# Attention scores with dense queries as weights and zero-filled key blocks as the streamed operand

### What is the reference?

```python
xn = layer_norm(x, norm_w, norm_b)
q = (xn @ q_w + q_b).reshape(Bx, Tx, H, -1)
k = (xn @ k_w + k_b).reshape(Bx, Tx, H, -1)
att = jnp.einsum('bnhl,bmhl->bnmh', q, k)
att = att + (1.0 - mask) * -1000000.0          # mask: [B, 1, T, 1]
att = jax.nn.softmax(att, axis=2)
v = ((xn @ v_w + v_b) * src_mask[:, :, None]).reshape(Bx, Tx, H, -1)
y = jnp.einsum('bnmh,bmhl->bnhl', att, v).reshape(Bx, Tx, Dx)
e = jax.nn.silu(emb) @ emb_w + emb_b
scale, shift = jnp.split(e[:, None, :], 2, axis=2)
h = layer_norm(y, sb_norm_w, sb_norm_b) * (1.0 + scale) + shift
return x + (jax.nn.silu(h) @ out_w + out_b)
```

### What was edited?

Queries and keys change places. VectorE now writes k twice with one head's rows zero (`k_blocks`), ScalarE copies q as it is (`q_rows`), and a score product takes 32 x 64 of dense q as weights and streams 128 columns: the 64 keys of one head and the 64 keys of the other. The lower and upper 64 partitions of a bank now belong to two batches, not to two heads. The mask bias is laid out to match, one batch in each half of the partitions, loaded by two transfers where there was one. The order of the k and q projections and of their weights changes with it, and the weights of q and k are cut into runs of 32 channels. The core of the diff:

```diff
-    Q, K, V = 0, 1, 2
+    K, Q, V = 0, 1, 2
...
-        mask_bias = sb("mask_bias", [P, B, N])
+        mask_bias = sb("mask_bias", [P, NU * NT, N])
...
-        q_blocks = sb("q_blocks", [P, C * UB, 2, N])
-        k_rows = sb("k_rows", [P, C, UT])
+        k_blocks = sb("k_blocks", [P, C * UB, 2, N])
+        q_rows = sb("q_rows", [P, C, UT])
...
-                sp.dma_start(mask_bias[:, first * UB:end * UB, :].rearrange("p b n -> p (b n)"),
-                             mask_flat[first * UT:end * UT].partition_broadcast(P)).then_inc(mask_bias_loaded, 16)
+                for b2 in range(2):
+                    sp.dma_start(mask_bias[64 * b2:64 * b2 + 64, first * NT:end * NT, :],
+                                 mask_halves[b2, first * NT:end * NT, :].partition_broadcast(64))\
+                        .then_inc(mask_bias_loaded, 16)
...
-            def evacuate_k(u, k_ps=proj[1]):
+            def evacuate_q(u, q_ps=proj[1]):
...
-                    probs_T[:, b // 2, :, (b % 2) * N:(b % 2 + 1) * N],
-                    s_bank[b].rearrange("p (j n) -> p j n", j=J), ACT.Exp).then_inc(exp_done, 1)
+                    probs_T[:, b // 2, (b % 2) * 4:(b % 2 + 1) * 4, :],
+                    s_bank[b].rearrange("p (j n) -> p j n", j=4), ACT.Exp).then_inc(exp_done, 1)
...
-            def place_q(u, q_ps=proj[0]):
+            def place_k(u, k_ps=proj[0]):
...
-                    scores[:, b, :, :].rearrange("p (x g) m -> p x g m", g=C),
-                    s_all[:, :].rearrange("p (x b g m) -> p b x g m", x=HG, b=UB, g=C)[:, b, :, :, :],
-                    mask_bias[:, bass.ds(u * UB + b, 1), :].rearrange("p (o q) m -> p o q m", q=1)
-                    .broadcast_to((P, HG, C, N)),
+                    scores[:, b, :, :].rearrange("p (x r) m -> p x r m", x=2),
+                    s_all[:, :].rearrange("p (x t r m) -> p t x r m", x=HG, t=NT, m=N)[:, b // 2, 2 * (b % 2):2 * (b % 2) + 2],
+                    mask_bias[:, bass.ds(u * NT + b // 2, 1), :].rearrange("p (o q) m -> p o q m", q=1)
+                    .broadcast_to((P, 2, 4, N)),
                     ALU.add).then_inc(masked_done, 1)
...
-                for b in range(UB):
+                for t in range(NT):
                     for g in range(C):
                         for x in range(HG):
                             rows = slice(32 * x, 32 * x + 32)
-                            at = (b * C + g) * N
-                            for h2 in range(2):
+                            at = (t * C + g) * P
+                            for b2 in range(2):
+                                b = 2 * t + b2
                                 last = nc.tensor.matmul(
-                                    s_bank[x][64 * h2:64 * h2 + 64, at:at + N], q_blocks[rows, g * UB + b, h2, :],
-                                    k_rows[rows, g, b * N:(b + 1) * N], start=True, stop=True)
+                                    s_bank[x][64 * b2:64 * b2 + 64, at:at + P], q_rows[rows, g, b * N:(b + 1) * N],
+                                    k_blocks[rows, g * UB + b, :, :], start=True, stop=True)
...
+                    project_k(u + 1)
                     project_q(u + 1)
-                    project_k(u + 1)
```

More of the change, by code:

```diff
@@ L76, in cond_self_attention_kernel @@
     mask_row = mask.rearrange("(t b) n -> t (b n)", b=2)
-    mask_flat = mask.rearrange("b n -> (b n)")
+    mask_halves = mask.rearrange("(t b) n -> b t n", b=2)
     ctx = ExitStack()
@@ L156, in cond_self_attention_kernel, with by_heads, cut @@
             "p (w c d) -> p w c d", w=3, c=C)
-        w_raw_heads = w_raw.rearrange("p n c (y a l) -> p n c a y l", a=2, l=L)
-        bias_raw_heads = bias_raw.rearrange("p n (y a l) -> p n a y l", a=2, l=L)
         w_full = scores[:, :, :, :].rearrange("p b j m -> p (b j m)")[:, 0:3 * C * D].rearrange(
             "p (w c d) -> p w c d", w=3, c=C)
-        w_full_heads = w_full.rearrange("p n c (a y l) -> p n c a y l", a=2, l=L)
+        def by_heads(n, w):
+            return w.rearrange("p (y a l) -> p a y l", a=2, l=L) if n == V else \
+                w.rearrange("p (x g r) -> p g x r", g=C, r=2 * L)
+        def cut(n, w):
+            return w.rearrange("p (a y l) -> p a y l", a=2, l=L) if n == V else \
+                w.rearrange("p (g x r) -> p g x r", g=C, r=2 * L)
         cond_sb = h_half[:, :, :, :].rearrange("p c b n -> p (c b n)")
@@ L184, in cond_self_attention_kernel @@
         mod_loaded = sem("mod_loaded")
-        w_loaded = [sem(f"{n}_w_loaded") for n in "qkv"]
+        w_loaded = [sem(f"{n}_w_loaded") for n in "kqv"]
         qkv_b_loaded = sem("qkv_b_loaded")
@@ L225, in cond_self_attention_kernel @@
         xT_done = sem("xT_done")
+        k_done = sem("k_done")
         q_done = sem("q_done")
-        k_done = sem("k_done")
         v_done = sem("v_done")
@@ L235, in cond_self_attention_kernel @@
         zT_hi_ready = sem("zT_hi_ready")
-        k_ready = sem("k_ready")
+        q_ready = sem("q_ready")
         v_staged = sem("v_staged")
@@ L248, in cond_self_attention_kernel @@
         zT_lo_ready = sem("zT_lo_ready")
-        q_ready = sem("q_ready")
+        k_ready = sem("k_ready")
         masked_done = sem("masked_done")
@@ L316, in load_mask_bias @@
                 if part > 0:
-                    sp.wait_ge(mask_bias_loaded, part * 16)
-                sp.dma_start(mask_bias[:, first * UB:end * UB, :].rearrange("p b n -> p (b n)"),
-                             mask_flat[first * UT:end * UT].partition_broadcast(P)).then_inc(mask_bias_loaded, 16)
+                    sp.wait_ge(mask_bias_loaded, part * 32)
+                for b2 in range(2):
+                    sp.dma_start(mask_bias[64 * b2:64 * b2 + 64, first * NT:end * NT, :],
+                                 mask_halves[b2, first * NT:end * NT, :].partition_broadcast(64))\
+                        .then_inc(mask_bias_loaded, 16)
             load(0, 0, 0)
@@ L323, in load_weights @@
                 sp.dma_start(w_raw[:, n, :, :], w.rearrange("(c k) n -> k c n", k=P)).then_inc(w_loaded[n], 16)
+            load_weights(K, k_w)
             load_weights(Q, q_w)
-            load_weights(K, k_w)
-            for n, v in enumerate((q_b, k_b, v_b)):
+            for n, v in enumerate((k_b, q_b, v_b)):
                 sp.dma_start(bias_raw[:, n, :], v.rearrange("(o n) -> o n", o=1)).then_inc(qkv_b_loaded, 16)
@@ L498, in scale_weights @@
                 act.wait_ge(w_loaded[n], 16)
-                nc.scalar.activation(w_full_heads[:, n, c], w_raw_heads[:, n, c], ACT.Copy,
+                nc.scalar.activation(cut(n, w_full[:, n, c, :]), by_heads(n, w_raw[:, n, c, :]), ACT.Copy,
                                      scale=norm_w_col[:, c:c + 1]).then_inc(w_scaled, 1)
@@ L519, in evacuate_zT @@
                                      ACT.Copy, bias=SHIFT).then_inc(zT_hi_ready, 1)
-            def evacuate_k(u, k_ps=proj[1]):
-                act.wait_ge(k_done, u + 1)
+            def evacuate_q(u, q_ps=proj[1]):
+                act.wait_ge(q_done, u + 1)
                 if since(u, 1):
                     act.wait_ge(s_done, u)
-                nc.scalar.activation(k_rows[:, :, :], k_ps[:, :].rearrange("p (g n) -> p g n", g=C), ACT.Copy)\
-                    .then_inc(k_ready, 1)
+                nc.scalar.activation(q_rows[:, :, :], q_ps[:, :].rearrange("p (g n) -> p g n", g=C), ACT.Copy)\
+                    .then_inc(q_ready, 1)
             def stage_v(u, p, v_ps=proj[0]):
@@ L579, in evacuate_embedding @@
                 last.then_inc(emb_ready, 1)
+            scale_weights(K, 0)
+            scale_weights(K, 1)
             scale_weights(Q, 0)
+            norm_x(0)
             scale_weights(Q, 1)
-            scale_weights(K, 0)
-            norm_x(0)
-            scale_weights(K, 1)
             evacuate_zT(0)
+            round_weights(K)
             round_weights(Q)
-            round_weights(K)
             norm_x(1)
             scale_weights(V, 0)
-            evacuate_k(0, first_proj[K])
+            evacuate_q(0, first_proj[Q])
             scale_weights(V, 1)
@@ L625, in iteration @@
                 if is_unit(u + 1):
-                    evacuate_k(u + 1)
+                    evacuate_q(u + 1)
                 if is_unit(u):
@@ L710, in _ @@
                 AX.XY, ALU.add).then_inc(head_rows_ready, 1)
-            full_weights(Q)
+            full_weights(K)
             norm_x_stats(1, 1)
@@ L722, in _ @@
             evacuate_zT(0)
-            weights_low(Q)
-            full_weights(K)
+            weights_low(K)
+            full_weights(Q)
             norm_x_mean(1)
             norm_x_variance(1)
-            weights_low(K)
+            weights_low(Q)
             dve.wait_ge(head_rows_ready, 1)
@@ L736, in form_mask_bias @@
             def form_mask_bias(u):
-                dve.wait_ge(mask_bias_loaded, (u + 2) * 8)
-                part = mask_bias[:, bass.ds(u * UB, MASK_UNITS * UB), :]
+                dve.wait_ge(mask_bias_loaded, (u + 2) * 16)
```

(45 more changed lines are left out.)

### What did one profiled run look like?

One profiled execution on the slowest core, in us unless ns is written; L12 is line 12 of the kernel. 1 busy time (PEld: TensorE's weight loads), 2 busy tenths in 40 slices (PEclk: granted clock), 3 DMA queues, 4 the chain that ended last, 5 costly groups with the idle time before them and its releaser, 6 DMA issues.

```text
span 439.0 us, 21815 instructions
## 1 busy us (share of the span) xinstructions
PE 417.4 (95%) x8525; PEld 395.3 (90%) x8525; DVE 378.7 (86%) x1030; ACT 318.2 (72%) x721; POOL 274.9 (63%) x333
## 2 busy tenths in 40 slices
PE   8879989998999999999999999999999999999874
PEld 6679879898999999999999999999999999999763
DVE  4688889886899999999999999999999999999741
ACT  4544687774877777878787777787878777777662
POOL 3144566764567676776666767667676676776741
PEclk9999999996999999999999999999999999999886
DMA  7422221222222223232322222232322221112211
GB/s 226 173 64 64 52 76 53 56 73 73 66 75 69 74 60 97 73 97 73 90 66 63 81 65 73 73 97 73 97 73 60 83 65 51 34 52 53 53 48 48
DMA packets 40189, 32.86 MB, mean 75 GB/s; under 512 B 3471, under 2 KB 37470, under 8 KB 40158
## 3 DMA queue, kind: packets, MB, share of 16 engines
q1 hardware_dynamic: 40150, 32.43, 26.4%
q10 hardware_dynamic: 8, 0.00, 0.0%
HBM read 15.12 MB, written 8.39 MB: 54 GB/s over the span
## 4 chain that ended last, share of the span: by engine, by line
PE 88%; DVE 4%; issue 4%; ACT 2%; POOL 2%; POOLq 0%; ACTq 0%; DVEq 0%
PE proj L962 21%; PE av_ps L1022 14%; PE s_all L1010 12%; PE s_all L1001 11%; PE proj L986 10%; PE proj L1052 10%; PE proj L954 4%; PE proj L1035 3%; PE proj L1059 1%; DVE scores L795 1%; POOL scores L407 1%; PE proj L1111 1%; DVE score_max L805 1%; ACT h_half L557 1%; PE s_all L962 0%
## 5 line engine op out<-in xcount | busy, mean ns | idle before, releaser
L407 POOL TENSOR_TENSOR scores<-scores,score_max 128x512 f32<-128x512 f32 x128 | 133.6, 1044 | 57.0 <-DVE score_max L805 56.8
L795 DVE TENSOR_TENSOR scores<-s_all,mask_bias 128x512 f32<-128x512 f32 x128 | 84.8, 683 | 24.8 <-PE s_all L1001 20.0
L805 DVE TENSOR_REDUCE score_max<-scores 128x8 f32<-128x512 f32 x128 | 87.1, 681 | 2.2
L557 ACT ACTIVATE h_half<-proj,shift,gain 128x64 f32<-128x64 f32 x256 | 79.1, 415 | 4.4 <-PE proj L1035 2.4
L546 ACT ACTIVATE probs_T<-s_all 128x512 f32<-128x512 f32 x128 | 69.7, 599 | 3.8 <-PE s_all L1010 3.4
L1022 PEld LDWEIGHTS av_ps<-v_blocks,probs_T 128*64 128x64 f32 x2048 | 64.3, 140 | 7.4 <-issue 7.3
L1010 PE MATMUL s_all<-ident,scores 128*128 128x128 f32 x512 | 68.0, 276 | 3.0 <-DVE scores L795 2.2
L1022 PE MATMUL av_ps<-v_blocks,probs_T 128*64 128x34 f32 x2048 | 68.4, 227 | 1.5 <-issue 1.4
L1010 PEld LDWEIGHTS s_all<-ident,scores 128*128 128x128 f32 x512 | 57.9, 142 | 4.2 <-POOL scores L407 4.2
L415 POOL TENSOR_TENSOR h_lo<-h_silu,h_hi 128x512 fp32r<-128x512 f32 x32 | 40.8, 1275 | 31.2 <-ACT h_hi L567 31.2
L400 POOL TENSOR_TENSOR ln_rstd<-ln_var,minus_half 128x2 f32<-128x2 f32 x32 | 23.5, 736 | 55.0 <-DVE ln_var L844 55.0
(11 more groups left out here) (101 smaller groups left out, 856.4 us busy)
## 6 DMA issues: line engine op xcount, KB each, us to landing
v_blocks<-v_stage SPq DMA_DIRECT2D x128, 68.0 KB, 2.1
x_all<-in_x SPq DMA_DIRECT2D x32, 256.0 KB, 3.8
out_dram<-x_all SPq DMA_DIRECT2D x32, 256.0 KB, 2.2
mask_bias<-in_mask_BxS_ff SPq DMA_DIRECT2D x16, 256.0 KB, 3.9
w_emb<-in_L_cond_emb_w SPq DMA_DIRECT2D x1, 1024.0 KB, 7.8
probs_T<-in_L_cond_q_w SPq DMA_DIRECT2D x1, 256.0 KB, 2.9
probs_T<-in_L_cond_k_w SPq DMA_DIRECT2D x1, 256.0 KB, 3.7
probs_T<-in_L_cond_v_w SPq DMA_DIRECT2D x1, 256.0 KB, 4.1
```

The source lines that it names most:

```text
L407: pool.tensor_tensor(scores[:, b, :, :], scores[:, b, :, :], score_max[:, b, :].rearrange("p (j o) -> p j o", o=1).broadcast_to((P, J, N)) ...
L557: last = nc.scalar.activation(h_half[:, c, b, :], y_ps[:, c * UT + b * N:c * UT + (b + 1) * N], ACT.Identity, scale=gain[:, c, bass.ds(u * ...
L795: nc.vector.tensor_tensor(scores[:, b, :, :].rearrange("p (x g) m -> p x g m", g=C), s_all[:, :].rearrange("p (x b g m) -> p b x g m", x=H ...
L805: nc.vector.tensor_reduce(score_max[:, b, :], scores[:, b, :, :], AX.X, ALU.max)\
```

### What were the times without the change?

| | before |
|---|---|
| time, median of 3 runs | 438.29 us (436.3 to 438.7) |
| the profiled execution's own time | 440.77 us |
| its span, first to last instruction | 439.0 us |
| TensorE products, busy | 417.4 us (95% of the span) |
| TensorE weight loads, busy | 395.3 us (90%) |
| VectorE busy | 378.7 us (86%) |
| ScalarE busy | 318.2 us (72%) |
| GpSimd busy | 274.9 us (63%) |
| TensorE's share of the chain that ended last | 88% |
| mean granted TensorE clock | 0.974 |

### What happened to the run time?

New time over old: 0.965, so faster.

The kernel after takes 422.4 us (422.3 to 424.7), the kernel before beside it 438.5 us (436.3 to 439.5). The ratio is 0.965, with a 95% interval of 0.960 to 0.970: faster by 16 us.

What follows compares the result with a forecast made beforehand. The prediction took TensorE to bound the kernel, with 0.3 us saved in each unit's score stage, 32 x 0.3 = 9.6 us, and no term for the mask. It forecast 429 us, 419 to 438 in 8 cases of 10.

Steps and rivals of the forecast that it cites:

- TensorE sets the end, so what the stage saves is saved in nearly every unit: Between two units' scores the chain of waits is TensorE alone, so a microsecond saved per unit is saved 32 times.
- Its size, 0.3 us a unit, from 0.2 to 0.5: Score stage: halving the products from 64 to 32 saves 0.3 us per unit, 9.6 us over 32 units.
- 0.87 us for eight tiles streaming at once: Score stage: time to stream a unit's 4096 columns with all eight tiles streaming, from 109 ns per 128-column transpose.
- 0.38 us or more of loading and issuing: Score stage before: the remainder beyond 0.87 us of streaming, about halved with the products, 0.2 us per unit.
- A little may be lost: VectorE's slack shrinks from about 1.7 to 1.4 us per unit, so some saving may be lost; no size given.
- The mask's loads become twice as many and half as large: Mask loading: the changed loads lie off the chain of waits, so they add no term.
- The strongest way to slower: Score stage: column halves serialise, stage takes 1.74 us, 0.5 us more per unit, kernel 454 us; slower by over 0.5%: 0.08.

### Why was the prediction right in its direction and short in its size?

The forecast was 429 us, faster by 9.6 us from a shorter score stage; it took 422.4, faster by 16.

**TensorE sets the end, so what the stage saves is saved in nearly every unit.** Right. The main cause of the measured gain is that the score stage of the kernel before was paced by its products and not by the columns they stream, and that it now has 32 of them and not 64: 0.32 us less in each of 31 units, 10 us. With all of the change in place but each 128-column product cut into two of 64, in the same turns of the row groups, the kernel took 437.9 us, 1.004 (1.000 to 1.008) of before. The stage went from 1.53 us to 1.14 (up to the next stage's start). Each product comes with a weight load, and no run tells the cost of the one from that of the other.

**Its size, 0.3 us a unit, from 0.2 to 0.5.** The term was mis-sized, and its inputs were misread. The stage was taken as 1.44 to 1.47 us and the unit as 11.96 us from timeline rows with 113 and 116 records. A whole stage has 128; the rows were cut by the ends of the stretch asked for. The true stage lasts 1.60 us, 1.38 and not 1.25 from its first start to its last, and the true unit 12.18 us. The forecast of 0.87 us for eight tiles streaming at once, from 109 ns per 128-column transpose, was near: after needs 0.94 us from its first to its last start, and with half of its columns left out 0.70. The step that failed is the next one, that the stage of before was streaming time plus 0.38 us or more of loading and issuing, of which halving the products saves about half. With half its columns left out it lost only 0.11 of its 1.60 us, so 10.9 ns a record was its pace, and halving the records let the stage fall until columns began to bind. The stage saved 0.39 us, inside the range but not 0.3. That the sum of 9.6 us comes so near to the 10 us that the units gave is luck: the saving was put too low, and the loss of the next step was not in the sum.

**"A little may be lost" to VectorE's slack.** Right, and measurable: of 0.39 us the unit kept 0.32, and the transposes of y grew by 0.11 us in the unit compared. The normalised y that they read was ready 0.39 us ahead of them before and 0.13 us after, which fits a wait, but the trace records none there. With the stage cut by a further 0.30 us, by leaving out half of the columns, the unit came to 11.76 us, with VectorE, GpSimd and ScalarE in the chain of waits and no TensorE. After has 0.1 us a unit left before that limit.

**"The mask's loads become twice as many and half as large".** They are twice as many and a quarter as large, 32 of 64 KB for 16 of 256 KB, as the mask bias itself takes half the space. Leaving them out of the sum was right: with them in place and the products cut in two, the time was that of before.

**The term that was missing: gaps of TensorE in code that is run for the first time.** 0.32 us in 31 units is 10 us, of 18.7 us between the profiled spans. Another 5.2 us were one unit of before that lasted 17.4 us and not 12.2. In it TensorE stood still for 2.02 us in a score stage, with no wait to show, and then ran at 1.2 GHz (granted clock 0.5) for about 7 us. The page before shows it in the tenth of its forty slices, where the granted clock dips to 0.6; the prediction did not price it:

```profile
PEclk9999999996999999999999999999999999999886
```

The kernel writes out the instructions of its first five units, runs the next 24 in a loop of two units a turn, and writes out the last three; this gap lies in the first turn. That it comes from code arriving late is inferred. These rows speak for it, from the pages before and after (packets, MB, share):

```profile
q8 instruction: 21, 0.34, 0.4%
q8 instruction: 16, 0.26, 0.3%
```

The queue moves instructions, 16 KB in a packet, and it moved five packets fewer after, where of the engines' counts on the page only TensorE's fell. In before a packet was moving from 97.8 to 99.2 us, and TensorE went on at 100.4. In all six gaps of 0.86 us or more in these traces, such a packet had ended 1.2 to 1.6 us before TensorE went on. Between 115 and 340 us, inside the loop, before moved none and TensorE had no such gap.

Which kernels have gaps is plainer than why. All five with 128 records a stage have them: before; the one with each product cut into two, 1.74 us at the same place; the one that also gives a row group four products in a row, 1.32 us at that place; before with half of its columns left out, 1.95 us at 376 us, behind the loop; and before with three units written out, 0.86 us at 75 us and 1.57 us at 393 us, which took 441.0 us. The three with 64 records have none, not even of 0.1 us: after, after with nine units written out (422.6 us), and after with half of its columns left out. The pace inside the stage does not decide it. The last of these has a record every 11 ns, as before has, and no gap; with four products in a row a record came only every 13.5 ns, and the gap was there. Nor does the code alone, as leaving out columns moved the gap. And after has a packet of that queue at 94.2 us, 1.3 us long, without a gap. Each trace is of one execution, and a gap may fall elsewhere in another. So the exact condition stays open.

The remaining 3.5 us of the span are 0.4 ahead of the first scores, 1.2 in the first six units, where before has three shorter gaps of 0.52, 0.24 and 0.62 us with nothing to wait for, and 1.9 in the last score stage and behind it, which were not taken apart. Nor is it known how much the gaps cost in executions without a profile; those of before scatter over 432 to 442 us, those of after over 422 to 425. The quickest of before, 432.2 us, is 10 us over after, as the shorter units alone would have it.

**The strongest way to slower: the two column halves serialise and the stage takes 1.74 us.** It did not come about. But a stage of that length exists. With each product cut into two and four products in a row for one row group, the stage took 1.71 us from the first to the last start, and the kernel 449.6 us. That the column halves then run one after the other is an inference from this length. The Trainium skill, "TensorE: Matmul & The Clock Gate", Part 3, "The mechanism", says that a weight load overlaps with products in flight only where the row group differs. The order's cost here fits it, as the same 64 products take 1.92 us with four in a row for a group and 1.60 us with two; that it is the loads that wait, no run shows.

### What carries over to other kernels?

Where many small products run on parts of the array at once, find out first whether the stage pays per product or per column: leave out half of the columns at the same count and look at the stage. If it hardly moves, stream more columns per weight load, even with zeros put in, until the columns bind, and keep the row groups taking turns. And read a stage's length from a row that has all of its records; a row cut by the window's edge is short.

### What did the runs show of the hardware?

- 32 x 64 products on eight parts of the array, two column halves by four row groups: 10.9 ns a record with 64 columns, 10.0 with 32 (1.27 us over 127 steps), 15 with 128, and 11 with 64 when only 64 records make the stage. Below 64 columns little more is to be had.
- The order of the same products alone is worth 0.32 us in 1.6, and 12 us over the kernel (449.6 us with four in a row for a row group against 437.9 with two).
- TensorE can stand still with nothing to wait for in code that it meets for the first time; that its instructions arrive late there is the likely cause, and not shown. Gaps of 0.9 to 2.0 us appeared in all five kernels with 128 records a score stage (1.5 to 1.9 us), and none in the three with 64 (0.9 to 1.2 us). In four of the traces a stretch at the 1.2 GHz level followed, 6.8 us long in three and 10.2 us in one, so that in before a gap of 2.0 us cost 5.2. In the fifth, with half of the columns of before left out, the granted clock stayed at 1.0 behind a gap of 1.95 us.
- The Trainium skill, "Runtime: NRT & Kernel Launch", section "Instruction fetch mechanics", says that fetching ahead is sequential and hidden behind the rate at which instructions are issued, and that kernels prefer full unrolling where possible, since a branch can force a fetch. If the gaps are late fetches, the traces here differ: the gaps lie in written-out code and in the first turn of the loop, while in before the later turns, 115 to 340 us, show no gap and no packet of that queue. Nor did more unrolling help: after took 422.6 us with nine units written out and 422.4 with five.
